# Second mixture of experts: the first half of the batches routed sparsely, the second half dense

## The edit

Batches 0 to 3 of the second mixture now take the sparse way in a new program, `routed_half`, with a block of its own between the second attention and the dense mixture; batches 4 to 7 stay dense. In the second attention run the layer norm, router, choice, ranks and places of 1,024 tokens and 16 scatters. `routed_half` then computes 2 steps of 4 tiles with the shared expert and 31 tiles of sorted slots in 8 steps of up to 4. `experts` starts at batch 4 (2 chunks instead of 4), issues the 16 gathers of the first half one per block from its first block on, and combines a batch at blocks 5, 9, 13 and 17. The preparation of the first dense chunk runs in `routed_half`.

```diff
 def attention(...):
+        ROUTED = {(2, 3): 1, (4, 1): 1, (4, 2): 1, (4, 3): 1, (5, 3): 1, (6, 0): 1, (6, 1): 1, (6, 2): 1, (6, 3): 1}
+        FINAL = {(2, 3): 2, (4, 3): 4}
+        def routing(b, g):                        # VectorE, after the rows' maxima of group g
+            if (b, g) in FINAL:
+                dve.wait_ge(x_new, FINAL[b, g])
+            for _ in range(ROUTED.get((b, g), 0)):
+                next(ahead["vector"])
+        def lend(b, n):                           # TensorE, a ring bank lent to the router
+            if (b, n) in LENT:
+                pe.wait_ge(ring_read, FILLS * b + n - 1)
+                next(ahead["tensor"])
...
+def routed_half(nc, ctx, X, bank, ident, d, first_stage, ahead):
+    E, HID = 16, 64
+    T = 4
+    PIECES = 2
+    PART = PIECES * T
+    TILES = (2 * P * PART + (P - 1) * E) // P
+    SHARED = PIECES
+    STEPS = [(T * s, T) for s in range(SHARED)] + [(j, min(T, TILES - j)) for j in range(0, TILES, T)]
+    def gather(pool, m):
+        b, t, j = m // 4, m // 2 % 2, m % 2
...
+        after(pool, x_new, b - 1)
+        nc.gpsimd.indirect_dma_start(fetched(b)[:, t, j, :], None, slots_out[0:TILES * P, :], ...)
...
+        def scatter():
+            pool.wait_ge(index_ready, 1)
+            for k in range(PART):
+                for j in range(2):
+                    nc.gpsimd.indirect_dma_start(slots, ..., xn[:, k, :], None).then_inc(scattered, 16)
...
+        # TensorE
+        load_owners(0)                            # 16 weight addresses into registers
+        for s in range(N):
+            if s == 3:
+                load_owners(LOADED)
+            if s >= 1:
+                up(s)                             # 4 matmuls 128x128 on W[:, owner]
+            if s + 2 < N:
+                turn(s + 2)                       # 4 transposes of the input
+            if s >= 1:
+                turn_hidden(s - 1)                # 4 transposes of the hidden values
+            if s >= 2:
+                down(s - 2)                       # 4 matmuls 128x128 on Wd[:, owner]
+            if s == 8:
+                pe.wait_ge(xT_ready, N)
+                next(ahead["tensor"])
+            if s == 9:
+                next(ahead["tensor"])
+        turn_hidden(N - 1)
+        down(N - 2)
+        down(N - 1)
+        next(ahead["tensor"])
...
 def experts(...):
-    CHUNKS = B * S // W
+    FIRST = done_first["batches"] * S // W
+    CHUNKS = B * S // W - FIRST
+    COMBINE = [4 * b + 5 for b in range(done_first["batches"])]
...
+                if blocks * c + i < done_first["gathers"]:
+                    done_first["gather"](pool, blocks * c + i)
...
+                if blocks * c + i in COMBINE:
+                    done_first["combine"](dve, COMBINE.index(blocks * c + i))
...
         run_attention1()
-        run_experts1()
+        run_half1()
+        run_dense1()
```

More of the change, by code:

```diff
@@ L78, in relative_attention @@
 def relative_attention(nc, X, ident, bank, x_dram, d, rel, ahead):
+    used = []
     with ExitStack() as ctx:
@@ L87, in sem @@
         def sem(name):
-            return ctx.enter_context(nc.semaphore("a0_" + name))
+            used.append(nc.alloc_semaphore(name="a0_" + name))
+            return used[-1]
         ctxT = sb("ctxT", [P, 2, S])
@@ L776, in _ @@
             next(ahead["tensor"])
+    nc.clear_and_free_semaphores(used)
 def routed_experts(nc, ctx, X, ident, bank, d, ahead, ahead_at):
@@ L1388, in routed_experts @@
                     scalar=scalar_program(nc.scalar), tensor=tensor_program(nc.tensor),
-                    gather=gather, combine=combine, x_new=x_new, route_read=route_read)
+                    gather=gather, combine=combine, x_new=x_new, route_read=route_read,
+                    slots=slots, slots_out=slots_out, before=before, ones=ones, half=half, W=W, xt=xt, ys=ys)
     def run():
@@ L1451, in attention @@
     XT, CHUNK, VALUES, FILLS = 0, 1, 5, 6
+    LENT = {(5, 0): 1, (5, 2): 2, (6, 4): 3, (7, 0): 4, (7, 4): 5}
     NS = 4
@@ L1507, in sync_program @@
             keys(b + 1, 1 - p)
-            if b == B - 4:
+            if b in (1, 4):
                 next(ahead["sync"])
@@ L1553, in gpsimd_program @@
         for b in range(B):
+            if b in (3, 5):
+                next(ahead["gpsimd"])
             if b + 2 < B:
                 inverse_deviation(b + 2, b % 2)
-            else:
-                next(ahead["gpsimd"])
             if b in (2, 3):
@@ L1563, in gpsimd_program @@
                 add_out_bias(b + 2)
+            else:
+                next(ahead["gpsimd"])
         add_value_bias(B - 1)
@@ L1659, in vector_program @@
                 statistics(b + 2, p)
-            elif more:
-                dve.wait_ge(x_new, 2)
-                next(ahead["vector"])
             maxima(b, 0, range(1, 2))
@@ L1667, in vector_program @@
             less_max(b, p, 0)
+            routing(b, 0)
             maxima(b, 1, one[0])
@@ L1675, in vector_program @@
             less_max(b, p, 1)
+            routing(b, 1)
             maxima(b, 2, one[0])
@@ L1684, in vector_program @@
             less_max(b, p, 2)
+            routing(b, 2)
             maxima(b, 3, one[0])
@@ L1694, in vector_program @@
             less_max(b, p, 3)
-        next(ahead["vector"])
-        next(ahead["vector"])
+            routing(b, 3)
         output(B - 1)
@@ L1767, in scalar_program @@
                 exps(b - 1, 3, lower)
+                if (b + 1, 2) in LENT or b == 5:
+                    next(ahead["scalar"])
                 exps(b - 1, 3, upper)
@@ L1771, in scalar_program @@
                 chunk(b + 1, 2)
-            else:
+            exps(b, 0, lower)
+            if (b + 1, 4) in LENT:
                 next(ahead["scalar"])
-            exps(b, 0, lower)
             if begun:
@@ L1781, in scalar_program @@
             exps(b, 1, lower)
-            if not more:
+            if b in (3, 7):
                 next(ahead["scalar"])
@@ L1787, in scalar_program @@
             exps(b, 2, lower)
+            if (b + 2, 0) in LENT:
+                next(ahead["scalar"])
             if further:
@@ L1792, in scalar_program @@
                 chunk(b + 2, 0)
-            elif more:
-                next(ahead["scalar"])
         oT(B - 1, 0)
@@ L1804, in fill @@
             after(pe, ring_read, FILLS * b + n - 1)
+            if (b, n) in LENT:
+                pe.wait_ge(ahead["route_read"], LENT[b, n])
             return bank_of(n)
+        def lend(b, n):
+            if (b, n) in LENT:
+                pe.wait_ge(ring_read, FILLS * b + n - 1)
+                next(ahead["tensor"])
         def xT(b, p):
@@ L1926, in tensor_program @@
                 by_key(b - 1, 1 - p, 3, one[1])
+            if more:
+                lend(b + 1, 2)
             scores(b, p, 0, one[2])
@@ L1929, in tensor_program @@
                 chunk(*n, 1)
-            else:
-                pe.wait_ge(ring_read, FILLS * B)
-                next(ahead["tensor"])
             if begun:
@@ L1948, in tensor_program @@
             by_key(b, p, 0, one[1])
+            if more:
+                lend(b + 1, 4)
             scores(b, p, 1, one[2])
@@ L1979, in tensor_program @@
             by_key(b, p, 2, one[1])
+            if further:
+                lend(b + 2, 0)
             weighted(b, p, 1, range(1, 2))
@@ L2026, in sb, with experts @@
+def experts(nc, ctx, X, ident, bank, d, tag, E, blocks, shared, n_scaled, weights_early, ahead, ahead_at, out_dram,
+            stored, done_first):
     def sb(name, shape, dt=F32, during=ctx):
@@ L2139, in X_chunk @@
     def X_chunk(c, t=0, n=T):
-        return X[:, c * W + t * P:c * W + (t + n) * P]
+        return X[:, (FIRST + c) * W + t * P:(FIRST + c) * W + (t + n) * P]
     NORMALIZE, TURN, LOGITS, CHOOSE, WEIGH, SPLIT = 0, 2, 3, 4, 7 if n_scaled else 6, 8
@@ L2160, in sync_program @@
             for c in range(CHUNKS):
+                for b in range(2 * c, 2 * c + 2):
+                    sp.wait_ge(done_first["x_new"], b + 1)
+                    sp.dma_start(to[:, IT * b:IT * b + IT], tokens(X, b, 0, IT).rearrange("p (t d) -> p t d", d=D)
+                                 ).then_inc(stored, 16)
                 sp.wait_ge(x_new, c + 1)
-                sp.dma_start(to[:, T * c:T * c + T], X_chunk(c).rearrange("p (t d) -> p t d", d=D)).then_inc(stored, 16)
-            sp.wait_ge(stored, 16 * CHUNKS)
+                t = T * (FIRST + c)
+                sp.dma_start(to[:, t:t + T], X_chunk(c).rearrange("p (t d) -> p t d", d=D)).then_inc(stored, 16)
+            sp.wait_ge(stored, 16 * (done_first["batches"] + CHUNKS))
     def gpsimd_program(pool):
@@ L2203, in weigh_hidden @@
                                     ALU.mult).then_inc(hid_weighed, 1)
-        inverse_deviation(0)
-        yield
         if weights_early:
@@ L2209, in gpsimd_program @@
                 weight_low(k)
+        yield
+        inverse_deviation(0)
+        yield
         input_low(0)
```

(21 more changed lines are left out.)

431 lines of the change are left out of this document (429 added, 2 removed).

## The program it belongs to

```python
x = x + attention0(layernorm(x), ctx)      # 16 heads, relative scores, causal
x = x + mixture0(layernorm(x))             # 8 experts of hidden size 192, best 2
x = x + attention1(layernorm(x), ctx)      # 16 heads, output projection
x = x + mixture1(layernorm(x))             # below

def mixture1(x):                           # E = 16 experts, M = 64 hidden, H = 128 features
    shared = silu(x @ ws_gate) * (x @ ws_up) @ ws_down
    scores = sigmoid(x @ gate_w.T)
    w, idx = top_k(scores, 2)
    w = 2.5 * w / (w.sum(-1, keepdims=True) + 1e-20)
    route = zeros(T, E).at[arange(T)[:, None], idx].set(w)
    g = einsum('th,ehm->etm', x, w_gate)
    u = einsum('th,ehm->etm', x, w_up)
    eo = einsum('etm,emh->eth', silu(g) * u, w_down)
    return einsum('te,eth->th', route, eo) + shared
```

## Where the time went without the edit

| what | value |
|---|---|
| time, median of 3 (lowest to highest) | 615.08 us (615.04 to 617.49) |
| the profiled execution: its time, its span | 615.65 us, 613.8 us |
| busy in the span: PE, DVE, ACT, POOL | 536.6, 421.7, 385.4, 263.4 us |
| dense second mixture: first expert matmul to the end | 511.6 to 613.8 us |
| POOL passes of the dense mixture (L2202), mean of one | 1,289 ns |
| POOL gathers of the first mixture (L916), mean of one | 981 ns |

### Profiler output for the unedited kernel

The page is one execution under the profiler, slowest core; times in us unless marked ns, Lnnn a source line. Parts: engine busy times, 40 slices in busy tenths (PEclk is TensorE's granted clock), DMA queues, the critical chain, the costliest instruction groups (busy, mean ns, idle before and its releaser), DMA issues. The chain is left out here.

```text
span 613.8 us, 11815 instructions
## 1 busy us (share of the span) xinstructions
PE 536.6 (87%) x3456; PEld 373.3 (61%) x3456; DVE 421.7 (69%) x1474; ACT 385.4 (63%) x828; POOL 263.4 (43%) x249
## 2 busy tenths in 40 slices
PE   4788789888887876897996999999999888999997
PEld 2456566566655654675885566666666556676764
DVE  3286567758766777662864888888888675878864
ACT  2567577776776643663684778678778754455443
POOL 6245446636553883474624503220021403554543
PEclk9689899999999899997998999999999998999999
DMA  9899999898977795564423210120410101000000
GB/s 276 235 332 314 264 305 274 277 301 261 302 220 243 217 333 184 128 175 120 119 52 77 74 38 24 45 61 1 131 35 9 28 1 40 1 18 0 20 18 17
DMA packets 106990, 85.46 MB, mean 139 GB/s; under 512 B 7440, under 2 KB 102672, under 8 KB 106800
## 3 DMA queue, kind: packets, MB, share of 16 engines
q1 hardware_dynamic: 97456, 76.89, 42.8%
q0 software_dynamic: 2192, 4.72, 2.6%
q10 hardware_dynamic: 7280, 3.09, 1.8%
HBM read 39.86 MB, written 36.44 MB: 124 GB/s over the span
## 5 line engine op out<-in xcount | busy, mean ns | idle before, releaser
L273 POOL TENSOR_TENSOR a_Tm<-a_T,a_rowmax 128x512 f32<-128x512 f32 (+1 forms) x58 | 85.0, 1468 | 92.8 <-DVE a_rowmax L348 90.1
L1614 DVE TENSOR_REDUCE a_nmax<-bank 128x2 f32<-128x512 f32 x128 | 87.1, 695 | 21.4 <-PE bank L1839 13.7
L1736 ACT ACTIVATE a_PT<-bank 128x512 f32<-128x512 f32 x128 | 73.9, 608 | 36.9 <-PE bank L1856 36.8
L348 DVE CUSTOM_DVE_ANT_0 a_T<-bank,a_tr 128x128 f32<-128x128 f32 (+1 forms) x256 | 75.4, 353 | 16.9 <-PE bank L647 13.9
L497 ACT COPY a_qe<-bank 128x512 f32<-128x512 f32 x96 | 54.8, 596 | 33.1 <-PE bank L636 29.0
L2520 PE MATMUL bank<-m_s_xparts,m_s_parts 128*128 128x512 f32 x216 | 67.7, 450 | 0.9 <-PEq L2005 0.9
L505 ACT ACTIVATE a_PT<-bank 128x512 f32<-128x512 f32 x96 | 54.7, 608 | 15.2 <-PE bank L656 14.4
L1856 PE MATMUL bank<-a_qm,a_kmask 128*128 128x256 f32 x256 | 62.4, 326 | 1.7 <-DVE a_qm L1623 1.1
L2202 POOL TENSOR_TENSOR m_s_hid<-m_s_scaled,m_s_bcS 128x512 f32<-128x512 f32 x32 | 41.1, 1289 | 49.3 <-DVE m_s_scaled L2340 43.2
L656 PE MATMUL bank<-identity,a_Tm 128*128 128x128 f32 x384 | 53.8, 276 | 6.6 <-ACT a_PT L505 4.4
L1856 PEld LDWEIGHTS bank<-a_qm,a_kmask 128*128 128x128 f32 x256 | 41.9, 189 | 26.7 <-issue 17.2
(11 more groups left out here) (215 smaller groups left out, 1143.8 us busy)
## 6 DMA issues: line engine op xcount, KB each, us to landing
relative_scores<-a_qe SPq DMA_DIRECT2D x32, 512.0 KB, 5.4
a_tr<-relative_scores SPq DMA_DIRECT2D x32, 512.0 KB, 6.2
relative_scores<-a_qe SPq DMA_DIRECT2D x32, 256.0 KB, 4.8
a_tr<-relative_scores SPq DMA_DIRECT2D x32, 256.0 KB, 4.4
a_kmask<-a_kst SPq DMA_DIRECT2D x64, 128.0 KB, 4.3
m_s_xt<-m_slots SPq DMA_DIRECT2D x22, 128.0 KB, 2.2
m_slots_out<-m_s_ys ACTq DMA_DIRECT2D x22, 128.0 KB, 1.8
m_slots<-m_s_zeros SPq DMA_DIRECT2D x6, 384.0 KB, 7.6
```

Of the source, the lines that this page charges most:

```text
L273: nc.gpsimd.tensor_tensor(Tm[:, g % 2, :, c], T[:, g % 2, :, c], rowmax[:, g % 2, t, :].unsqueeze(2).to_broadcast([P, HH, P * (t + 1)]), A ...
L348: ins = nc.vector.tensor_tensor_reduce(out=T[:, g % 2, hh, c], in0=src[:, k * n:k * n + n], in1=tr[:, g, hh, c], scale=1.0, scalar=LOWEST, ...
L1614: nc.vector.tensor_reduce(nmax[:, g % 2, f // 2, c:c + QUAD + 1:QUAD], score_bank(u, f)[:].rearrange("p (h j) -> p h j", j=S), AX.X, ALU.m ...
L1736: nc.scalar.activation(PT[:, g % 2, f].rearrange("p j i -> p (j i)"), stb[f % 2][:], ACT.Exp, scale=SCALE).then_inc(pt_ready, 1)
```

## Expected

TensorE was taken to bound the dense mixture. The sum was 615.1 - 48.8 (dense chunks) + 40 (sparse block) + 5 (routing) + 1.5 (gathers) = 612.8 us, brought to 612 by small gains, with a range of 602 to 621.

## Timing with the edit

The kernel now needs 3.4% more time.

The changed kernel takes 638.19 us (median of 4, 631.03 to 640.13) against 615.1 us: 1.034 times the time of before, 95% interval 1.029 to 1.038. It is slower by 23 us. The profiled execution took 640.13 us, with a span of 638.3 us, 24.5 us more than the span of before.

A forecast was written before the change was run, and what follows sets the result against it.

The forecast's parts named there:

- The saving of two dense chunks: Dense part of the second mixture: two chunks left at 24.4 us each, taking 53.5 us in place of 102.2, removing 48.8 us.
- The sparse block: New block between second attention and dense mixture: ten steps of 2.9 us, plus fill, drain, start and routing, adding 40 us.
- The routing in the attention: Second attention: 17 us of small VectorE operations and 3.5 us of TensorE work, mostly fitting into idle time, adding 5 us.
- The way to the other side: Second attention: routing delays row maxima, costing 9 us, sparse block 43, time 619 us; slower by over 0.5% had chance 0.27.
- The small gain: Tail of the second attention: it loses the dense chunk's routing, which helps bring the likeliest time from 612.8 to 612 us.
- The gathers: Dense part: a 0.98 us gather beside GpSimd's 1.29 us pass in each of 16 blocks, adding 1.5 us.

## Afterwards

### Why the prediction was wrong

I forecast 612 us, 3 us faster, and it was 638 us, 23 us slower. The main cause is the routing inside the second attention: that stage grew from 141.0 to 157.8 us, the largest of three costs that together outweigh what the sparse way saves. With VectorE's part of the routing left out (the places taken from the first mixture) the stage took 147.9 us and the kernel 625.0 us in place of 638.2; of these 13 us 9.8 fell in the attention, and 3.1 in an earlier stretch that the edit doesn't touch.

- **The saving of two dense chunks** was forecast as 48.8 us, at 24.4 us a chunk. That held: with the gathers and combinations left out, the two remaining chunks took 54.3 us, where 53.5 us had been worked out.
- **The sparse block** was forecast at 40 us and added 42.4. A step took 3.05 us in place of 2.9, and the block began and ended at the lower clock (1.2 GHz from 535.1 to 545.3 and from 572.6 us on). Two chunks out and this block in leave a gain of 48.8 - 42.4 = 6.4 us at the very most. That is the whole budget from which all else had to be paid.
- **The routing in the attention** was forecast at 5 us: "VectorE has room for most, TensorE for little". This is the step that failed. The room wasn't there: VectorE was 79% busy (111.3 of 141.0 us), but its idle pieces were waits for TensorE in a loop in which each waits for the other over two score banks. The amount of work was not the mistake, I had estimated 17 us on VectorE: with its choice, places and weights left out, 11.9 us of its busy time went and the stage shrank by 9.8 us, so each microsecond cost 0.8. Up to 3.4 of the 9.8 us came by the clock: with the whole change TensorE ran at 1.2 GHz for 6.8 us of the stage, without VectorE's routing for none. Leaving out the layer norm of the routed tokens gave 2.6 us more. TensorE's added matmuls, for which I had seen little room, were not what cost: cutting them as well took 2.8 us off its busy time and 0.6 off the stage, while its waits for ScalarE's reading of the bank that it lends to the router rose from 0.9 to 3.3 us. That lending had no term in my sum, and it is the likely main part of the 3.7 us that no run splits. The way to the other side that I had named, a crowded VectorE, was this mechanism, but sized at 9 us against a measured 16.8 for the stage. The small gain that I expected from taking the dense chunk's routing out of the attention's tail didn't come: the stage's last step took 11.2 us before, and 11.2 us with VectorE's routing left out.
- **The gathers** were forecast at 1.5 us, because GpSimd's 0.98 us and its pass of 1.29 us fit into a block of 2.5 us. Together with the combinations on VectorE, to which I had given no price, they cost 6.7 us: without both the dense part took 54.3 us, with them 61.0. Of this 3.2 us are lost before the transposes of the second chunk's routing, in a chain of small VectorE operations and combinations, and 3.5 us behind them. There GpSimd's passes and gathers alternate in the chain of waits, one pair in 2.4 us where a block takes 2.5, so that time once lost is not made up; this last reason is read from the trace, and no run tested it.
- **A stage that the diff barely touches** was forecast at nothing and came 6.4 us later. TensorE ran at 1.2 GHz for 23.9 us of the 138 us before the first residual addition, against 10.2 us before; 13.7 us more at half the clock can cost up to 6.8 us, and TensorE's busy time there grew by 6.6 us with the same program. So the lower clock fits as what cost the time; why it came is open. Changing only the handling of the first attention's semaphores in the kernel before gave 620.8 us in the median, with a lower clock in four of five runs and the old time in the fifth, at a ratio whose interval still touches 1.

The steps add up: 6.4 + 16.8 + 42.4 - 41.2 = 24.4 us in the profiled executions (before the attention, in it, the sparse block, the dense part), against 0 + 5 + 40 - 47.3 = -2.3 forecast.

### What to carry to other kernels

An engine's idle share in a loop where two engines wait for each other over two buffers need not be room: work put there cost 0.8 of its own length here, whether in long pieces or in short ones (157.8 and 157.6 us). Before work is moved into another stage, ask whose result that stage's bottleneck waits for, and price additions to that engine in full. And compare the new part with the old part first, by itself: here it left 6.4 us, which three side costs, each under a sixth of its stage (6.4 us before the attention, 16.8 in it, 7.6 in the dense part), ate nearly five times over. An engine that looks busy through a stretch can also be a slow one: read the granted clock of each stage beside its busy time.

### What the runs showed of the hardware

A small VectorE operation that meets a GpSimd pass can take as long as the pass. A tensor-scalar operation over 128x64 that takes 0.19 us took 1.45 us beside a pass of 1.30 us, in the timeline of the kernel after:

```profile
592.42 1.45 DVE L2859 TENSOR_SCALAR m_s_ez<-m_s_ez 128x64 f32<-128x64 f32 x1
592.51 1.30 POOL L2777 TENSOR_TENSOR m_s_hid<-m_s_scaled,m_s_bcS 128x512 f32<-128x512 f32 x1
```

Without the gathers the same operation met no pass:

```profile
591.00 0.19 DVE L2845 TENSOR_SCALAR m_s_ez<-m_s_ez 128x64 f32<-128x64 f32 x1
```

The Trainium skill, page "SBUF — State Buffer", section "SBUF: two separate sides", says that VectorE in its two-port modes, or with two inputs from this memory, and GpSimd take turns on one pair of ports, held for a whole instruction. The trace agrees in that the operation ends 0.06 us after GpSimd's pass; whether it was in such a mode no row shows, and its record starts 0.09 us ahead of the pass, so the rows don't tell which of the two came first. The effect is not new with the change: a tensor-scalar operation over 128x4, 0.17 us long at its shortest, took 1.28 us in three of four cases in the kernel before. With the gathers GpSimd's passes fell on two more operations of the second chunk's routing, this one and a copy (1.39 us in the chain, against 0.23 without gathers). The two lengthened by 2.4 us together, half of the 4.7 us by which VectorE's way through that routing became longer (8.1 to 12.8 us).

The granted clock fell to 1.2 GHz at the hand-overs between stages. The sparse block has two such stretches of 10.2 us: one from 535.1 us, after TensorE had been busy for 4.2 of the attention's last 7.0 us, and one from 572.6 us, in its last steps, where TensorE was busy for 3.4 of the 6.0 us from 571 to 577. Before, the one hand-over from the attention to the dense part had a single stretch of 3.4 us.
